# Spreading the products of a landmark inverse over all items, and reordering the query half of a Nystrom attention

### Which function is being tuned?

```python
def _L1_attn_ref(x, ln_w, ln_b, w_qkv, w_out, b_out, res_w):
    HEADS = 8; DIM_HEAD = 16; LANDMARKS = 32; PINV_ITERS = 6; KERNEL = 33
    def moore_penrose_pinv(x, iters=PINV_ITERS):
        ...
        for _ in range(iters):
            xz = x @ z
            z = 0.25 * (z @ (13.0 * I - xz @ (15.0 * I - xz @ (7.0 * I - xz))))
        return z
    ...
    q_l = q.reshape(b, h, m, l, dh).mean(axis=3)
    k_l = k.reshape(b, h, m, l, dh).mean(axis=3)
    sim1 = jnp.einsum('bhid,bhjd->bhij', q, k_l)
    sim2 = jnp.einsum('bhid,bhjd->bhij', q_l, k_l)
    sim3 = jnp.einsum('bhid,bhjd->bhij', q_l, k)
    a1 = jax.nn.softmax(sim1, axis=-1)
    a2 = jax.nn.softmax(sim2, axis=-1)
    a3 = jax.nn.softmax(sim3, axis=-1)
    a2_inv = moore_penrose_pinv(a2)
    out = a1 @ a2_inv @ (a3 @ v)
    res = jax.lax.conv_general_dilated(v, res_w, ...)   # 33 taps along the tokens
    out = out + res
    ...
    out = out @ w_out + b_out
    return x + out
...
t = _to_tokens(x)
t = t + _L1_attn_ref(_ln_t(t), ...)
t = t + _L1_ffn_ref(_ln_t(t), ...)
```

### What was edited?

- Landmarks: every one of the 32 slots gets 3 product groups (96 groups as before). The loop body holds 16 slots, run once as a loop and once written out, in place of 4 slots in three stretches. Within a slot the values of the same item are projected between the first and the second group, the keys of the next item after the transposes, and the third group comes last. The half-precision input xs gets two buffers and is made two items ahead. ScalarE does the exponentials first.
- The scale YSC of the half-precision split is put into the normalized tokens once, so that the high part is a plain copy and the low part a plain subtraction.
- Query half: mt, its mask and n2 come at the front of an item instead of behind the projection of the queries; the next item's low part and the masked landmark keys (kb) are made on POOL instead of VectorE.

```diff
--- before.py
+++ after.py
@@ -992,7 +992,7 @@
                     dve.tensor_tensor(t.res[:, e, :], x, t.res[:, e, :], ALU.add).then_inc(s.res, 1)
                     dve.wait_ge(s.r2, n + 1)
                     dve.wait_ge(s.res, n + LEAD + 1)
-                    dve.tensor_tensor(x, t.xc[:, e, :], t.r2[:, e, :], ALU.mult).then_inc(s.xh, 1)
+                    dve.scalar_tensor_tensor(out=x, in0=t.xc[:, e, :], scalar=YSC, in1=t.r2[:, e, :], op0=ALU.mult, op1=ALU.mult).then_inc(s.xh, 1)
                     dve.wait_ge(s.xh, n + LEAD + 1)
                     dve.tensor_reduce(item(a.xm, n), x.rearrange("p (m l) -> p m l", l=LT), AX.X, ALU.add)
                 pipeline(dve, HB, [center, normalize], NL, lambda k: dve.wait_ge(t_in[k], 32))
@@ -1007,25 +1007,27 @@
             qb=([P, 2, H, LM], F32), x=([P, NM, LM], F32), xt=([P, NM, LM], F32), z=([P, NM, LM], F32),
             xzt=([P, NM, LM], F32), m=([P, NM, LM], F32), mx=([P, NM], F32), sm=([P, NM], F32), top=([P, 2 + NG], F32),
             bd=([P, P], F32), ones=([1, P], F32), one=([1, 4], F32), sc=([P, 1], F32), eye=([P, LM], F32),
-            xs=([P, L], F16), k=([P, L], F32), vt=([P, TT, P], F32), q3=([P, H, LM], F32), e3=([P, 2, L], F32),
+            xs=([P, 2, L], F16), k=([P, L], F32), vt=([P, TT, P], F32), q3=([P, H, LM], F32), e3=([P, 2, L], F32),
             e3t=([P, 2, TT, P], F32), m3=([P, 2], F32), s3=([P, 2], F32), r3=([P, 2], F32)))
         s = sems(nc, ctx, "lm", "pool prod lk qb sim sub ex dve a2 tops scale pe step passed "
                           "xhi xs k_ps k_sb vt_ps vt_sb s3_ps m3 e3 et_ps et_sb av_ps av")
         bank = [ps[:, k, :] for k in range(8)]
         S, PB, V = bank[0:4], bank[4:6], bank[6:8]
-        STEP = 4
+        ITEMS, PER_ITEM = 16, 3
+        def group(part, j, k):
+            G = PER_ITEM * j + k
+            return part * (ITEMS * PER_ITEM) + G, part * (ITEMS * PER_ITEM // (4 * NG)) + G // (4 * NG), G // NG % 4, G % NG
         def over_items(eng, slot):
-            with eng.Fori(0, PINV) as it:
-                for j in range(STEP):
-                    slot(it * STEP + j, it * 2 + j // 2, j % 2, it, j, False)
-            with eng.Fori(PINV, B // STEP - 1) as it:
-                for j in range(STEP):
-                    slot(it * STEP + j, it * 2 + j // 2, j % 2, it, None, False)
-            for j in range(STEP):
-                n = B - STEP + j
-                slot(n, n // 2, n % 2, B // STEP - 1, None, n == B - 1)
+            with eng.Fori(0, B // ITEMS - 1) as part:
+                for j in range(ITEMS):
+                    slot(part * ITEMS + j, part * (ITEMS // 2) + j // 2, j % 2, part, j, False)
+            for j in range(ITEMS):
+                n = B - ITEMS + j
+                slot(n, n // 2, n % 2, B // ITEMS - 1, j, n == B - 1)
         with nc.Block() as block:
             @block.gpsimd
@@ -1040,7 +1042,7 @@
                     for h in range(2):
                         act.wait_ge(s.prod, 2 * k + h + 1)
                         act.activation(o[:, HB * h:HB * h + HB, :].rearrange("p b m -> p (b m)"), bank[2 * k + h], ACT.Identity,
-                                       bias=a.bqkv[:, k:k + 1], scale=1.0 / LT).then_inc(s.lk, 1)
+                                       bias=a.bqkv[:, k:k + 1], scale=1.0 / (LT * YSC)).then_inc(s.lk, 1)
                 for g in range(NG):
                     act.wait_ge(s.sub, g + 1)
                     m = t.x[:, GM * g:GM * g + GM, :]
@@ -1048,9 +1050,9 @@
                 def high(n, bb, h):
-                    if not isinstance(n, int) or n:
+                    if not isinstance(n, int) or n >= 2:
                         act.wait_ge(s.vt_ps, 2 * n)
-                    act.activation(t.xs[C * h:C * h + C, :], item(a.x, bb)[C * h:C * h + C, :], ACT.Copy, scale=YSC).then_inc(s.xhi, 1)
+                    act.activation(t.xs[C * h:C * h + C, h, :], item(a.x, bb)[C * h:C * h + C, :], ACT.Copy).then_inc(s.xhi, 1)
                 def keys_out(n):
                     for e in range(2):
@@ -1060,26 +1062,27 @@
                 def values_out(n):
                     act.wait_ge(s.av_ps, 2 * (n + 1))
                     for e in range(2):
-                        act.wait_ge(s.vt_ps, 2 * n + e + 1)
+                        act.wait_ge(s.vt_ps, 2 * (n + 1) + e + 1)
                         act.activation(t.vt[:, 4 * e:4 * e + 4, :].rearrange("p j n -> p (j n)"), V[e], ACT.Copy, scale=1.0 / SC).then_inc(s.vt_sb, 1)
-                def slot(n, bb, h, it, step, last):
-                    values_out(n)
-                    if not last:
-                        high(n + 1, bb + h, 1 - h)
+                def slot(n, bb, h, part, j, last):
                     for hh in range(2):
                         act.wait_ge(s.m3, 2 * n + hh + 1)
                         act.activation(t.e3[:, hh, :], row(ps[:, 2 * hh:2 * hh + 2, :]), ACT.Exp, bias=t.m3[:, hh:hh + 1],
                                        accum_out=t.s3[:, hh:hh + 1]).then_inc(s.e3, 1)
-                    if not last:
-                        keys_out(n + 1)
+                    values_out(n)
+                    if not isinstance(n, int) or n + 2 < B:
+                        high(n + 2, bb + 1, h)
                     for hh in range(2):
                         for e in range(2):
                             act.wait_ge(s.et_ps, 4 * n + 2 * hh + e + 1)
                             act.activation(t.e3t[:, hh, 4 * e:4 * e + 4, :].rearrange("p j n -> p (j n)"), S[2 * hh + e], ACT.Copy).then_inc(s.et_sb, 1)
+                    if not last:
+                        keys_out(n + 1)
                 act.sem_inc(s.et_sb, 4)
                 high(0, 0, 0)
+                high(1, 0, 1)
                 keys_out(0)
                 over_items(act, slot)
@@ -1114,29 +1117,31 @@
                 pe.wait_ge(s.tops, 3)
                 pe.matmul(bank[5][:, 0:1], t.ones[:, :], t.one[:, 2:3], start=True, stop=True).then_inc(s.tops, 1)
-                def product(step, g, it):
+                def product(part, j, k):
+                    G, it, step, g = group(part, j, k)
                     lhs, rhs = ((t.xt, t.z), (t.xzt, t.m), (t.xzt, t.m), (a.zt, t.m))[step]
-                    hold(pe, s.passed, s.step, 4 * NG * it + NG * step + g + 3)
+                    hold(pe, s.passed, s.step, G + 3)
                     for n in range(GM * g, GM * g + GM):
                         for q in range(4):
                             r = slice(Q * q, Q * q + Q)
                             mm = pe.matmul(PB[g % 2][r, LM * (n % GM):LM * (n % GM) + LM], lhs[r, n, :], rhs[r, n, :], start=True, stop=True)
                     mm.then_inc(s.pe, 1)
-                def keys(n):
+                def keys(n, h):
                     pe.wait_ge(s.xs, n + 1)
                     if not isinstance(n, int) or n:
                         pe.wait_ge(s.vt_sb, 2 * n)
                     for e in range(2):
-                        pe.matmul(V[e], a.wqkv_hi[:, 1, :], t.xs[:, BK * e:BK * e + BK], start=True, stop=False)
-                        pe.matmul(V[e], a.wqkv_lo[:, 1, :], t.xs[:, BK * e:BK * e + BK], start=False, stop=True).then_inc(s.k_ps, 1)
-                def values(n):
+                        x = t.xs[:, h, BK * e:BK * e + BK]
+                        pe.matmul(V[e], a.wqkv_hi[:, 1, :], x, start=True, stop=False)
+                        pe.matmul(V[e], a.wqkv_lo[:, 1, :], x, start=False, stop=True).then_inc(s.k_ps, 1)
+                def values(n, h):
                     for e in range(2):
                         pe.wait_ge(s.k_sb, 2 * n + e + 1)
                         for j in range(4):
-                            x = t.xs[:, P * (4 * e + j):P * (4 * e + j) + P]
+                            x = t.xs[:, h, P * (4 * e + j):P * (4 * e + j) + P]
                             pe.matmul(V[e][:, P * j:P * j + P], x, a.wqkv_hi[:, 2, :], start=True, stop=False)
                             mm = pe.matmul(V[e][:, P * j:P * j + P], x, a.wqkv_lo[:, 2, :], start=False, stop=True)
                         mm.then_inc(s.vt_ps, 1)
@@ -1171,25 +1176,20 @@
                             mm = pe.matmul(S[hh][:, 0:C], t.e3t[:, hh, j, :], t.vt[:, j, C * hh:C * hh + C], start=(j == 0), stop=(j == TT - 1))
                         mm.then_inc(s.av_ps, 1)
-                def slot(n, bb, h, it, step, last):
+                def slot(n, bb, h, part, j, last):
                     sim3(n)
-                    if step is not None:
-                        product(step, 0, it)
-                        product(step, 1, it)
+                    product(part, j, 0)
+                    values(n, h)
+                    product(part, j, 1)
+                    transpose3(n)
                     if not last:
-                        keys(n + 1)
-                    transpose3(n)
-                    if step is not None:
-                        product(step, 2, it)
-                    if not last:
-                        values(n + 1)
```

(146 more changed lines are left out.)

### What did one profiled run look like?

One profiled execution on the slowest core, in us unless ns is written; L12 is line 12 of the kernel. 1 busy time (PEld: TensorE's weight loads), 2 busy tenths in 40 slices (PEclk: granted clock), 3 DMA queues, 4 the chain that ended last, 5 costly groups with the idle time before them and its releaser, 6 DMA issues. The chain is left out here.

```text
span 4640.0 us, 115108 instructions
## 1 busy us (share of the span) xinstructions
PE 3714.4 (80%) x47486; PEld 1970.0 (42%) x47486; DVE 2468.7 (53%) x3257; ACT 1872.2 (40%) x3379; POOL 452.7 (10%) x729
## 2 busy tenths in 40 slices
PE   1399999999999999999955687887888887555554
PEld 0244444444444444444422566665555553233332
DVE  6356666665566666656428544443777775311121
ACT  0244444444444444444325233334444443333332
POOL 0111111111011111111002000000222220000000
PEclk9699999999999999999977688888888889755555
DMA  6432332233233223323123000000000000000000
GB/s 118 102 78 71 78 84 70 68 87 86 69 86 75 71 73 82 88 67 87 29 48 97 11 4 4 4 3 5 14 13 13 10 14 5 0 18 0 18 18 18
DMA packets 95288, 219.01 MB, mean 47 GB/s; under 512 B 38843, under 2 KB 47171, under 8 KB 94883
## 3 DMA queue, kind: packets, MB, share of 16 engines
q1 hardware_dynamic: 65379, 124.35, 11.6%
q0 software_dynamic: 29504, 88.48, 7.8%
HBM read 49.06 MB, written 25.37 MB: 16 GB/s over the span
## 5 line engine op out<-in xcount | busy, mean ns | idle before, releaser
L450 PE MATMUL ps<-conv_hi,cw_glu_hi 128*128 128x512 f16 x2048 | 779.7, 381 | 4.7 <-DVE conv_lo L681 4.7
L451 PE MATMUL ps<-conv_lo,cw_glu_hi 128*128 128x512 f16 x2048 | 777.5, 380 | 0.0
L452 PE MATMUL ps<-conv_hi,cw_glu_lo 128*128 128x512 f16 x2048 | 777.3, 380 | 0.0
L1788 PE MATMUL ps<-rn_yx,fw_vw 128*32 128x32 f32 x4096 | 331.4, 252 | 298.5 <-ACT rn_yx L1800 296.3
L691 DVE SCALAR_TENSOR_TENSOR conv_th<-ps,cw_bglu,conv_th 128x512 f32<-128x512 f32 x256 | 192.1, 751 | 430.7 <-PE ps L452 429.4
L1788 PEld LDWEIGHTS ps<-rn_yx,fw_vw 128*32 128x32 f32 x4096 | 193.5, 141 | 436.5 <-ACT rn_yx L1800 434.1
L1800 ACT ACTIVATE rn_yx<-ps 64x32 f32<-64x32 f32 x1024 | 194.6, 190 | 433.7 <-PE ps L1788 433.7
L450 PEld LDWEIGHTS ps<-conv_hi,cw_glu_hi 128*128 128x128 f16 x2048 | 200.2, 98 | 344.3 <-DVE conv_sv L695 62.9
L435 PE MATMUL ps<-conv_zb,cw_toep 64*32 64x64 f32 x8192 | 285.6, 218 | 73.1 <-DMA conv_za<-conv_zt 64.1
L379 POOL DMA_DIRECT2D conv_zb<-conv_zt x384 | 193.4, 510 | 1491.0 <-PE ps L435 872.7
L435 PEld LDWEIGHTS ps<-conv_zb,cw_toep 64*32 64x32 f32 x8192 | 245.0, 107 | 182.9 <-issue 182.9
(11 more groups left out here) (338 smaller groups left out, 6429.4 us busy)
## 6 DMA issues: line engine op xcount, KB each, us to landing
conv_za<-conv_zt SPq DMA_DIRECT2D x128, 264.0 KB, 4.4
conv_zb<-conv_zt POOLq DMA_DIRECT2D x128, 264.0 KB, 4.7
conv_za<-conv_zt SPq DMA_DIRECT2D x256, 131.9 KB, 5.5
conv_zb<-conv_zt POOLq DMA_DIRECT2D x256, 131.9 KB, 5.5
prep_xall<-in_x_dram SPq DMA_DIRECT2D x8, 1024.0 KB, 30.0
conv_xin<-in_x_dram SPq DMA_DIRECT2D x32, 256.0 KB, 3.5
conv_xo<-in_x_dram POOLq DMA_DIRECT2D x64, 128.0 KB, 2.7
conv_tokens<-conv_xo POOLq DMA_DIRECT2D x64, 128.0 KB, 2.4
```

What stands on the lines that cost most here:

```text
L450: pe.matmul(o, w.glu_hi[:, k, col], t.hi[:, par, k, tok], start=(k == 0), stop=False)
L451: pe.matmul(o, w.glu_hi[:, k, col], t.lo[:, par, k, tok], start=False, stop=False)
L452: mm = pe.matmul(o, w.glu_lo[:, k, col], t.hi[:, par, k, tok], start=False, stop=(k == CH - 1))
L1788: mm = pe.matmul(ps[k:k + Q, n % 8, 0:B], f.vw[:, k:k + Q], t.yx[:, n, :], start=True, stop=True)
```

### What were the times without the change?

| | us |
|---|---|
| median of 3 runs | 4641.7 (4634.41 to 4647.44) |
| profiled execution, its own time | 4641.47 |
| its span in the profile | 4640.0 |
| PE busy | 3714.4 (80%) |
| DVE busy | 2468.7 (53%) |
| ACT busy | 1872.2 (40%) |
| POOL busy | 452.7 (10%) |
| landmark slots (first to last maximum of a slot) | 2630.1 to 3220.8 |
| attention (first to last masked product) | 3252.2 to 3854.3 |
| mean granted TensorE clock | 0.866 |

### Faster or slower?

The edit saved 3.2% of the run time.

The kernel with the change took 4494.1 us (4488.3 to 4496.2), against 4638.8 us before: ratio 0.9684, 95% interval 0.9666 to 0.9702, so about 147 us faster by the ratio (the medians lie 145 us apart).

A forecast was written before the change was run, and what follows sets the result against it. TensorE was taken as the longest engine in the landmark slots, and its wait for the masked product as attention's one large wait. Gains of 56 + 65 = 121 us led from 4642 to 4520 us, 8 times in 10 between 4455 and 4590.

The forecast's parts named there:

- Landmarks, forecast 56 us: Landmark stage: three groups per slot, new order and early residual bring 32 slots to 16.8 us each, 538 us for about 594.
- the gap of maximum and exponential: Landmark slot: the change puts the values and two product groups into this gap; no separate size given.
- the wait of the keys for the residual: Landmark stage: TensorE's 26.0 us wait, nearly all in slots without products, goes when the residual is made two items ahead.
- Busy TensorE time: Landmark stage: stays unchanged at about 475 us over all 32 slots, nearly 15 us each.
- A slot without products: Landmark stage before the change: the last 8 slots carry no product groups and take about 13.3 us each.
- Attention, forecast 65 us: Attention stage: 99 us of waits for the masked product go, 32 us return, with a few us of clock either way.
- the masked product at the front of the item: Attention: moved where its input is ready, it removes TensorE's one large wait, 99.2 us or about 3.2 us per item.
- 32 us that return ahead of the transposes: Attention: shorter wait of about 1 us per item before the softmax transposes, paced by VectorE's sums and POOL's multiplications.
- the 1.6 us per item that leave VectorE: Attention: about 1.6 us of work per item moves from VectorE to POOL, which is at 22%.
- a few us of clock either way: Attention: allowance for the granted clock around 99 minus 32 us, giving 65 us.
- The rival, 4665 us: Both stages trade waits: ScalarE's 2.2 us a slot and POOL's subtraction slowing VectorE eat the 121 us; slower 0.05.

### Why was the prediction right in sum and wrong in one of its reasons?

**The measured outcome and its main cause.** The change made the kernel 147 us faster (ratio 0.9684). 84 us come from the landmark stage, measured with that part alone. There the new order of the slot and the spreading of the product groups pay together: order alone gave 27 us and spreading alone 14 us, of which perhaps 10 us are the longer loop body (bodies of 8 slots alone gave 9 us). The new order with the loop body of 16 slots gave 47 us, and spreading the groups in that order 37 us more. The rest comes from attention, and there from the work that moved from VectorE to POOL: moved alone it gave 73 us, the reorder alone gave nothing (ratio 1.0005, 0.9995 to 1.0015), and the whole change without the reorder was as fast as with it (0.9672 for 0.9684).

**The total.** Forecast was 4520 us, with 4455 to 4590 us as the range; measured 4494.1 us. The direction and the range held, with 147 us gained for 121 forecast.

**Landmarks, forecast 56 us, measured 83 by the profile.** What was foreseen came: TensorE is the longest engine in both kinds of slot, the groups fill the gap of maximum and exponential, and the wait of the keys for the residual (26.0 us) went away. The sum was 32 slots of 16.8 us each, 15 us of them busy TensorE time and 2 us waits, for 594 us before. A slot takes 16.3 us. Three terms were mis-sized.

- Busy TensorE time was taken as fixed at about 475 us for 32 slots, which fits the kernel before (463 us in a window of 587 us, clock 0.88). After the change it is 438 us in 508 us at clock 0.94, or about 451 us for 32 slots: 24 us more gained.
- The waits were put at 2 us a slot and are 2.3 us (70 us idle in 508): 8 us less gained. They are no new wait behind the new order. 57.5 us in 53 waits stand as "issue" inside the product groups, where the kernel before has 66.5 us in 39.
- A slot without products was put at 13.3 us and took 14.6 us, so that the 32 slots before took 604 us and not 594: 10 us more gained.

Together that is 26 us, which is the miss. The prediction named one of the waits that would go. TensorE's idle time in the stage fell by 54 us (124 to 70): 26 us are the wait for the residual and 21 us "issue" ahead of the key similarities, 20 us of it at the five jumps back of the loop of 4 slots, where TensorE stands 3.7 to 4.2 us and its next matmuls run at the low clock (3.34 us for 1.95). Under the new order the long body was worth about 20 us, under the old one 9 us for bodies of 8. The Trainium skill, "Advanced Engine Details and Errata", Control Flow Timing, states about 108 ns for a compare-and-branch; the 4.24 us in this trace are far more, so the branch by itself is not what costs. In the trace a 16 KB packet on the instruction queue lands within each of these waits, and TensorE starts 1.8 to 1.9 us after it has ended.

**Attention, forecast 65 us, measured 65, with the cause named wrongly.** The prediction gave the gain to the masked product at the front of the item, which takes a wait of 99.2 us away, less 32 us that return ahead of the transposes. This step failed. With that reorder alone the 99.2 us did go, but 78.0 us came back ahead of the transposes (58.0 for POOL's multiplications, 20.0 for a VectorE transpose). Busy TensorE time also rose, to 516 us in 595 (501 us in 600 before), and nothing was gained. The mask wait was a symptom: in VectorE's order of work the next item's low part (the subtraction that makes the second half of the half-precision input) and the masked landmark keys stood ahead of the mask and of the softmax sums that the transposes need. The prediction mentioned the 1.6 us per item that leave VectorE, but gave them no term. These were the term: 1.6 us over 32 items is 51 us, and VectorE also waited 25.4 us in these 602 us for ScalarE ahead of the low part, which the work took with it. With the work moved alone, the time between the first and the last masked product shrank by 70 us (602.1 to 532.2): the wait for the mask fell by 32 us (99.2 to 66.8), of which 5 us came back ahead of the transposes, and busy TensorE time by 42 us (502 to 460) at clock 0.96 for 0.87. VectorE was idle for 150 of 602 us before, so what held TensorE up was not a full engine but the place of this work in its order.

That the sum came out at 65 us is luck. The whole change keeps 60.1 us of waits ahead of the transposes and not 32 us, so that between the first and the last masked product TensorE's idle time fell by 40 us (100 to 60) and not by 67. Its busy time, for which the prediction allowed "a few us of clock either way", fell by 26 us (502 to 477) as the clock rose from 0.87 to 0.95.

**The rival, 4665 us.** It didn't come. It was that ScalarE and POOL would slow the two stages. In the landmark stage ScalarE's two copies and the conversion do stand ahead of the copies for the weighted sums, but with three groups in the slot TensorE doesn't wait for them. Where the new order was run with slots without groups it does, by 0.87 us a slot. POOL's subtraction takes 2.13 us for VectorE's 1.22 us, and VectorE's large operations are no slower beside it: its subtractions into the softmax take 692 ns after and 691 ns before, its sums 644 and 662 ns. (The mask takes 424 ns for 360, but does so with the reorder alone too, without POOL's new work.) Two rows of the kernel after:

```profile
L1517 POOL TENSOR_TENSOR at_xs<-aw_x,at_xs 64x1024 f16<-64x1024 f16 (+1 forms) x32 | 68.0, 2126 | 673.0 <-ACT at_xs L1494 673.0
L1572 DVE TENSOR_TENSOR at_e<-ps,at_mx 128x512 f32<-128x512 f32 x128 | 88.5, 692 | 4.4
```

The Trainium skill, "Perfetto Trace Analysis", Optimizing Scalar/DVE Operations, says that GPSIMD and VectorE share a read port, so that moving work between the two might not help. Here it helped by 73 us: POOL had stood idle for 78% of the stage, and the work moved had stood ahead of what TensorE waited for.

**What stays open.** That "issue" at the jumps back and inside the product groups is a wait for instructions is read from the times of the packets; why they come late, and what the stage would take without these waits, was not tried. Nor was the old order and old distribution in the body of 16 slots, so the share of the layout in the 14 us of spreading is taken from bodies of 8 slots. In attention the low part and the masked landmark keys were moved together, so their shares are not known, nor is how much of the 70 us the higher clock gave by itself.

### What carries over to other kernels?

When the longest engine waits for a second one, ask where in the second one's order of work the awaited instruction stands: moving the consumer only moves the wait, and taking work from ahead of the awaited instruction shortens it. Here 1.6 us per item taken off VectorE, with a wait for ScalarE of 0.8 us per item that stood ahead of them, gave 73 us, and moving the masked product gave nothing.

Filler work is worth most where the slot has an idle stretch that it fits. Make the order that opens the stretch first, then spread: the first three groups cost 0.9 us each and the fourth 2.4 us in the new order, all about 1.4 us in the old one.

Give the busy time of the longest engine a term of its own when its waits change: in each of the two stages some 25 us came back as busy time at a higher granted clock, where the sum had nothing or "a few us".

When "issue" stands ahead of an instruction, look at the instruction queue of the DMA in the same stretch, and count the jumps back of the loops.

### What did the runs show of the hardware that was not expected?

- In the landmark stage of the kernel before, each of the five jumps back to the start of a loop of 4 slots costs TensorE 3.7 to 4.2 us of "issue" and the low clock for the next matmuls; leaving the loop costs 0.29 us. Bodies of 8 slots, with two jumps back, took "issue" ahead of the key similarities from 21.4 us to 9.0 us.
- In the landmark stage of the kernel before, all 37 waits of over 1 us for "issue" at these jumps and inside the product groups end 1.2 to 1.9 us after a 16 KB packet on the instruction queue has ended (2.3 to 3.0 us after it began). TensorE, which runs some 14,700 small matmuls in 587 us here, waits for its own code. In attention, where a pass of the loop has some 270 matmuls and weight loads and not 4,700, the queue moved 2 packets in 600 us, and TensorE has no such wait.
- The sum of the waits doesn't say how the clock will be: in attention 99.2 us in 31 waits of up to 3.9 us came with a granted clock of 0.87, 66.8 us in 31 waits of up to 2.2 us with 0.96, and 78.0 us in 86 waits of at most 1.6 us, close together ahead of the transposes, with 0.88.
